# The prologue and unit 0 of a two-layer CIN kernel, rearranged

## What was changed

The half chunk of unit 0 goes into layer 1 as one plain fp32 matmul over its first 32 rows, without a cast and a subtraction; the parting of f0's half chunk moves to step 9 of unit 0. GpSimd does one gather of unit 1, then its lower parts of f1 and f0, and then unit 1's other three gathers. All that prepares unit 1 (pick, turns, products, parts, layer 1, hi and lo) stands at later steps of unit 0. The cast of f0 moves from step 1 to step 5. The fillers on TensorE are two narrow ones, six wide float32r ones, and two wide ones behind the first pick, in place of ten and four narrow ones. Three blocks of f1 are in flight, not two. ScalarE takes over a copy of the a rows, and its order in the prologue changes.

```diff
-AT_F1_LAST = 5
-F1_IN_FLIGHT = 2
+AT_F1_LAST = 3
+F1_IN_FLIGHT = 3
-AT_X_0 = 10
+AT_X_0 = 14
+AT_LO_Z_0 = {CHUNKS - 1: 23, LAST: 24}      # unit 0; others keep {3: 18, LAST: 20}
+AT_LAYER1_1 = [20, 21, 23, 26, 28]          # unit 0; others keep [17, 18, 19, 23, 25]
-AT_F0_HI = 1
+AT_F0_HI, AT_F0_PARTS = 5, 9
-AT_PICK = {1: 1}
-AT_X_HI = {1: 3}
-AT_X_LO = {1: 6}
-AT_TURN = {1: {9: 0, 10: 1, 12: 2, 14: 3, 16: LAST}}
-AT_A_COPY = {1: 7}
+AT_PICK = {1: 11}
+AT_X_HI = {1: 12}
+AT_X_LO = {1: 13}
+AT_TURN = {1: {15: 0, 16: 1, 18: 2, 20: 3, 22: LAST}}
+AT_A_COPY = {1: 14}
-AT_TURNED_PRODUCT = {1: [10, 12, 13, 15, 17]}
-AT_TURNED_HI_Z = {1: [12, 13, 15, 17, 18]}
+AT_TURNED_PRODUCT = {1: [16, 17, 19, 21, 22]}
+AT_TURNED_HI_Z = {1: [17, 19, 20, 22, 23]}
+FILL = (2, 6, 2)
...
 # GpSimd
             gather(0)
-            gather(1)
+            gather(1, [0])
             for c in F1_POOL:
...
             pool.wait_ge(f0_hi_done, 1)
             nc.gpsimd.tensor_tensor(f0_lo[:, :, :], f0[:, :, :], f0_hi[:, :, :].bitcast(f32),
                                     ALU.subtract).then_inc(f0_lo_done, 1)
+            gather(1, range(1, TILES))
             gather(2)
...
 # TensorE, layer1
                 if first and part == 0:
                     pe.wait_ge(f0_folded, 2)
-                    pe.wait_ge(f0_parted, 3)
+                    pe.wait_ge(f0_in, 16)
-                if c == LAST:
-                    pe.wait_ge(lo_z_done[LAST], part + 1)
+                if c == LAST and part < FIRST_PARTS:
+                    pe.wait_ge(products, product_at(part, c))
+                    done = nc.tensor.matmul(dst, f0s[0:FIELDS, :], z_first[0:FIELDS, c, cols], start=first, stop=last)
+                elif c == LAST:
+                    pe.wait_ge(f0_parted, 3)
+                    pe.wait_ge(lo_z_done[LAST], part + 1 - FIRST_PARTS)
                     done = nc.tensor.matmul(dst, f0p[:, :], tile_first(z_hi), start=first, stop=last)
...
+            def fill(n):
+
+                for _ in range(n):
+                    nc.tensor.matmul(y_ps[0][:, :], turns[:, 0, :], turns[:, 0:CHUNKS, :].rearrange("p c n -> p (c n)"),
+                                     start=True, stop=True)
...
             pe.wait_ge(eye_in, 16)
-            keep_warm(WARM[0], y_ps[0])
+            keep_warm(FILL[0], y_ps[0])
+            pe.wait_ge(turns_done, 1)
+            fill(FILL[1])
             pe.wait_ge(pick_done, 1)
             pick_first(0)
-            keep_warm(WARM[1], y_ps[0])
+            fill(FILL[2])
...
 # ScalarE
             upper_of_w1([0, 1])
             first_hi(0)
             upper_of_w1([2])
...
+            first_a(0)
             upper_of_w1([3])
             first_hi(1)
-            upper_z(0, LAST)
-            upper_of_w1([4, 5])
+            upper_of_w1([4])
+            first_a(1)
             hi(0)
+            upper_of_w1([5])
+            relu_1(0)
             upper_of_w1([6])
-            relu_1(0)
-            upper_z(1, LAST)
...
-                    if look and q == AT_HI:
+                    if look and q == (AT_HI if u else 26):
-                    if look and q == AT_RELU:
+                    if look and q == (AT_RELU if u else 28):
...
 # VectorE
-            nc.vector.tensor_copy(f0p[:, :], f0s).then_inc(f0_parted, 1)
...
+            def part_f0():
+                nc.vector.tensor_copy(f0p[:, :], f0s).then_inc(f0_parted, 1)
+                dve.wait_ge(f0_parted, 1)
+                for g in (1, 3):
...
-            lower_z(0, LAST)
             first_lo(1)
-            cols = slice(W // FIRST_PARTS, W)
-            nc.vector.tensor_copy(a_rows[:, cols], turn_ps[:, cols]).then_inc(a_copied[1], 1)
             lo(0)
             for c in FIRST_PRODUCTS:
                 product(1, c)
-            lower_z(1, LAST)
...
+                    if u == 0 and q == AT_F0_PARTS:
+                        part_f0()
...
-                    if look and q == AT_LO:
+                    if look and q == (AT_LO if u else 27):
-                    if look and q == AT_Z1:
+                    if look and q == (AT_Z1 if u else 30):
```

More of the change, by code:

```diff
@@ L320, in hi_z_to @@
         def hi_z_to(part, c):
-            if part < FIRST_PARTS:
-                return part + 1
-            return FIRST_PARTS + (part - FIRST_PARTS) * NC + c + 1
+            return (part - FIRST_PARTS) * NC + c + 1
         @block.sync
@@ L594, in _ @@
                         layer1(1, FIRST_LAYER1[AT_LAYER1_0.index(q)])
-                    if look and q in AT_LAYER1:
-                        layer1(part_of(u + 1), AT_LAYER1.index(q))
+                    at_layer1 = AT_LAYER1 if u else AT_LAYER1_1
+                    if look and q in at_layer1:
+                        layer1(part_of(u + 1), at_layer1.index(q))
                     if look and u + 1 in TURNED:
@@ L670, in upper_z @@
                 act.wait_ge(products, product_at(part, c))
-                if part > 0:
-                    act.wait_ge(cur_done, part)
-                nc.scalar.copy(z_hi[:, c, cols], (z if u else z_first)[:, c, cols]).then_inc(hi_z_done, 1)
+                act.wait_ge(cur_done, part)
+                nc.scalar.copy(z_hi[:, c, :], z[:, c, :]).then_inc(hi_z_done, 1)
             def hi(part):
@@ L729, in place_a, with first_a @@
                 nc.scalar.copy(turn_ps[:, :], a_rows[:, :]).then_inc(a_placed, 1)
+            def first_a(half):
+                act.wait_ge(x_lo_done, half + 1)
+                cols = slice(half * W // FIRST_PARTS, (half + 1) * W // FIRST_PARTS)
+                nc.scalar.copy(a_rows[:, cols], turn_ps[:, cols]).then_inc(a_copied[half], 1)
             upper_of_w1([0, 1])
@@ L733, in _ @@
             upper_of_w1([2])
-            act.wait_ge(x_lo_done, 1)
-            cols = slice(0, W // FIRST_PARTS)
-            nc.scalar.copy(a_rows[:, cols], turn_ps[:, cols]).then_inc(a_copied[0], 1)
+            first_a(0)
             upper_of_w1([3])
             first_hi(1)
-            upper_z(0, LAST)
-            upper_of_w1([4, 5])
+            upper_of_w1([4])
+            first_a(1)
             hi(0)
+            upper_of_w1([5])
+            relu_1(0)
             upper_of_w1([6])
-            relu_1(0)
-            upper_z(1, LAST)
             for u in range(UNITS):
@@ L844, in lower_z @@
                     half = slice(P // 2, P)
-                    made = nc.vector.tensor_tensor(z_hi[half, LAST, cols], (z if u else z_first)[half, LAST, cols],
-                                                   z_hi[half, LAST, cols].bitcast(f32), ALU.subtract)
+                    made = nc.vector.tensor_tensor(z_hi[half, LAST, :], z[half, LAST, :],
+                                                   z_hi[half, LAST, :].bitcast(f32), ALU.subtract)
                 else:
@@ L906, in _ @@
             nc.vector.tensor_tensor(f0[:, :, :], fa, fb, ALU.add).then_inc(f0_folded, 1)
-            nc.vector.tensor_copy(f0p[:, :], f0s).then_inc(f0_parted, 1)
             dve.wait_ge(f0_folded, 1)
             nc.vector.tensor_copy(f0[0:FIELDS, 0, :], fa[0:FIELDS, 0, :]).then_inc(f0_folded, 1)
[L910 to L914, removed]
+            def part_f0():
+                nc.vector.tensor_copy(f0p[:, :], f0s).then_inc(f0_parted, 1)
+                dve.wait_ge(f0_parted, 1)
+                for g in (1, 3):
+                    part = slice(g * FIELDS, (g + 1) * FIELDS)
+                    nc.vector.tensor_tensor(f0p[part, :], f0s[part, :], f0p[part, :].bitcast(f32),
+                                            ALU.subtract).then_inc(f0_parted, 1)
             def first_lo(half):
@@ L969, in _ @@
                     if look:
-                        for chunk in AT_LO_Z:
-                            if q == AT_LO_Z[chunk]:
+                        for chunk, at in (AT_LO_Z if u else AT_LO_Z_0).items():
+                            if q == at:
                                 lower_z(part_of(u + 1), chunk)
-                    if look and q == AT_LO:
+                    if look and q == (AT_LO if u else 27):
                         lo(part_of(u + 1))
-                    if look and q == AT_Z1:
+                    if look and q == (AT_Z1 if u else 30):
                         sum_1(part_of(u + 1))
```

## The computation

```python
e = stack([tbl_f[ids[:, f]] for f in range(32)], axis=1)      # 512 x 32 fields x 32
x0 = prev = e
for W in (filter_0, filter_1):                                # 1024 x 128, then 4096 x 128
    z = einsum('bhd,bmd->bhmd', x0, prev).reshape(b, h * m, d)
    prev = relu(einsum('bpd,pn->bnd', z, W[0])); outs.append(prev)
z = sum(concatenate(outs, axis=1), axis=-1)                   # 512 x 256
h = concatenate([z, dense_ctx], axis=1)
h = maximum(h @ W_top1 + b_top1, 0.0); h = maximum(h @ W_top2 + b_top2, 0.0)
y = h @ W_top3
```

## Baseline

| | before |
|---|---|
| median (range) of 3 runs | 146.87 us (146.85 to 147.97) |
| the profiled execution: its time, its span | 147.93 us, 146.4 us |
| spans of the eight cores | 141.3 to 146.4 us |
| busy in the span: TensorE, VectorE, GpSimd, ScalarE | 90%, 77%, 73%, 67% |
| granted TensorE clock, mean of a core | 0.933 to 0.971 |

### One profiled run, no edit

The page is one execution under the profiler, slowest core; times in us unless marked ns, Lnnn a source line. Parts: engine busy times, 40 slices in busy tenths (PEclk is TensorE's granted clock), DMA queues, the critical chain, the costliest instruction groups (busy, mean ns, idle before and its releaser), DMA issues.

```text
span 146.4 us, 2916 instructions; the slowest of 8 cores (141.3 to 146.4 us)
## 1 busy us (share of the span) xinstructions
PE 131.9 (90%) x598; PEld 109.2 (75%) x598; DVE 113.3 (77%) x322; ACT 97.8 (67%) x316; POOL 106.5 (73%) x76
## 2 busy tenths in 40 slices
PE   0669699995899979999999999999999999999794
PEld 0758687882688658888888888888888888788792
DVE  0161638783998999999998899999888799999510
ACT  3230447956666648999966889996688888884111
POOL 1775646772479987579999998999999998887000
PEclk9999999999689999999999999999999999999965
DMA  1857658301001222210012221000000000000000
GB/s 26 171 164 176 175 107 204 87 12 39 6 4 22 100 105 99 103 57 0 2 63 105 101 100 68 0 7 0 0 0 2 0 0 4 0 4 0 0 0 5
DMA packets 5811, 7.75 MB, mean 53 GB/s; under 512 B 1426, under 2 KB 2834, under 8 KB 5794
## 3 DMA queue, kind: packets, MB, share of 16 engines
q1 hardware_dynamic: 5282, 7.30, 17.3%
q0 software_dynamic: 512, 0.26, 1.3%
HBM read 7.30 MB, written 0.26 MB: 52 GB/s over the span
## 4 chain that ended last, share of the span: by engine, by line
PE 74%; DVE 12%; issue 10%; DMA 2%; ACT 0%; SPq 0%; DVEq 0%; ACTq 0%
PE y_ps L617 19%; PE y_ps L621 19%; PE y_ps L618 19%; PE cur_ps L549 3%; DVE scaled L990 3%; PE y_ps L651 2%; DMA ident<-eye 2%; DVE scaled L871 2%; DVE sums L871 1%; PE cur_ps L556 1%; PE cur_ps L554 1%; PE cur_ps L553 1%; PE y_ps L487 1%; PE turn_ps L470 1%; DVE z_hi L845 1%
## 5 line engine op out<-in xcount | busy, mean ns | idle before, releaser
L789 ACT ACTIVATE scaled<-y_ps,x 128x128 f32<-128x128 f32 x260 | 73.7, 376 | 14.4 <-PE y_ps L621 14.1
L990 DVE SCALAR_TENSOR_TENSOR scaled<-y_ps,x,scaled 128x128 f32<-128x128 f32 x252 | 69.5, 343 | 8.2 <-PE y_ps L621 7.1
L433 POOL TENSOR_TENSOR scaled<-scaled 128x1024 f32<-128x1024 f32 (+3 forms) x24 | 59.4, 2475 | 4.5 <-ACT scaled L789 2.2
L617 PE MATMUL y_ps<-f_hi,cur_hi 128*128 128x512 f32 x128 | 51.7, 404 | 2.7 <-DVE z L836 2.4
L621 PE MATMUL y_ps<-f_hi,cur_lo 128*128 128x512 f32 x128 | 50.6, 395 | 0.0
L618 PE MATMUL y_ps<-f_lo,cur_hi 128*128 128x512 f32 x128 | 50.6, 395 | 0.0
L617 PEld LDWEIGHTS y_ps<-f_hi,cur_hi 128*128 128x128 f32 x128 | 24.4, 191 | 8.6 <-issue 3.7
L621 PEld LDWEIGHTS y_ps<-f_hi,cur_lo 128*128 128x128 f32 x128 | 24.3, 190 | 5.4
L618 PEld LDWEIGHTS y_ps<-f_lo,cur_hi 128*128 128x128 f32 x128 | 24.3, 190 | 4.9
L392 POOL DMA_INDIRECT rows<-table,index x16 | 15.9, 996 | 4.6 <-issue 3.4
L401 POOL TENSOR_TENSOR z_lo<-z,z_hi 128x512 fp32r<-128x512 f32 x9 | 11.5, 1295 | 8.1 <-ACT z_hi L674 8.1
(11 more groups left out here) (76 smaller groups left out, 115.3 us busy)
## 6 DMA issues: line engine op xcount, KB each, us to landing
b_rows<-xt_dram SPq DMA_DIRECT2D x10, 256.0 KB
f_raw<-f SPq DMA_DIRECT2D x8, 256.0 KB, 2.8
wt_sb<-wt SPq DMA_DIRECT2D x2, 512.0 KB
w_sb<-w SPq DMA_DIRECT2D x1, 576.0 KB
a_rows<-xt_dram SPq DMA_DIRECT2D x2, 256.0 KB
rows<-table,index POOLq DMA_INDIRECT x16
xt_dram<-rows SPq DMA_DIRECT2D x4, 64.0 KB
ident<-eye SPq DMA_DIRECT2D x1, 64.0 KB, 3.1
```

The lines of the kernel that those rows point to most:

```text
L433: nc.gpsimd.tensor_tensor(t[:, :, 0:half, :], t[:, :, 0:half, :], t[:, :, n - half:n, :], ALU.add).then_inc(level_done, 1)
L617: nc.tensor.matmul(bank[:, :], hi, f1_hi[:, f1_block(c)], start=True, stop=False)
L789: mul = nc.scalar.mul(scaled_rows[:, first + r, :], y_bank(u * STEPS + q)[:, r * FEATS:(r + 1) * FEATS], x[:, u, j * FIELDS + h:j * FIELDS ...
L990: nc.vector.scalar_tensor_tensor(acc, y_bank(step)[:, r * FEATS:(r + 1) * FEATS], x[:, u, j * FIELDS + h:j * FIELDS + h + 1], acc, ALU.mul ...
```

## On the chip

Run time went up by 4.8%.

| | before | changed |
|---|---|---|
| median of 10 runs each, same chip | 146.94 us | 154.56 us |
| range | 145.81 to 154.88 us | 154.11 to 155.2 us |
| ratio, 95% interval | 1 | 1.0485, [1.0436, 1.0534] |
| profiled execution, slowest core | core 3, span 146.4 us | core 1, span 152.9 us |

The change makes the kernel 7.6 us slower.

What follows compares the result with a forecast made beforehand. TensorE was taken as busy 90% of the span, with the change acting where it still waits, in the prologue and unit 0. The sum was 146.87 - 1.0 - 0.5 + 0.2 = 145.6 us, range 143.4 to 147.8 us.

Steps and rivals of the forecast that it cites:

- Prologue: Before the first step: plain fp32 removes the half chunk's wait for a cast and a subtraction; 1.0 us gained.
- the 0.2 us that I counted: In layer 1 of the prologue: the half chunk's matmul takes about 0.2 us longer in plain fp32.
- Unit 0, first half: Steps 1 to 15: about 4 us to be had, less a new wait and part of the clock loss; net 0.5 us gained.
- 4 us to be had: Unit 0, steps 1 to 15: TensorE's 2.43 us wait for VectorE's product plus some 1.6 us at a lower clock.
- a new wait: At the pick of step 11: TensorE waits 2 to 3 us for three late gathers of unit 1.
- the clock loss: Unit 0, steps 1 to 15: matmuls at a lower clock after a wait, some 1.6 us before; part of it returns.
- End of unit 0: VectorE's z_lo of chunk 3 still meets POOL's tree at step 23, layer 1 ends at step 28; 0.2 us lost.
- The other side: Strongest slower case: gathers land 2 us later, TensorE's clock drops, another wait comes before unit 1; 148.3 us.

## Looking back

### Why the prediction was wrong

The prediction was 145.6 us, 143.4 to 147.8, with a chance of 0.19 for slower by over 1%. The kernel took 154.56 us against 146.94, a ratio of 1.0485.

**The main cause.** Unit 0 became 5.9 us longer on cores 0 to 3, which set the end, and 4.7 us longer on the others. Three of unit 1's gathers, issued behind a cast moved to step 5, kept TensorE waiting 2.7 to 2.8 us at unit 1's pick. The rest of unit 1's work, moved to later steps, made the last 16 steps of unit 0 over 3 us longer and gave little back before them on the cores that set the end. Putting parts back splits the 5.9 us on cores 0 to 3: with all of unit 1's gathers issued first again unit 0 took 37.75 us, not 40.2; with unit 1's other work at its old steps as well, 34.5; the kernel before took 34.3. The late gathers are thus 2.45 us of it, the later places 3.2, and the rest 0.2 (one profile of each kernel).

The whole times agree with that split but do not fix it. They were 152.2 us with the gathers first, 149.4 with the other work back too, and 147.95 for the kernel before beside them: about 2.4 us for the gathers (154.56 less 152.2), 2.8 for the places, and 1.5 for the new prologue, of which it is not certain that it is above zero, since its ratio of 1.0099 has an interval from 0.998 to 1.0217. That is 6.6 of the 7.6 us: the changed kernel was not run again beside them, and the kernel before took 1.0 us more there than beside the changed one, so the gathers may be up to 3.4 us. One of the four runs with the gathers first took 150.3 us; taken alone it would make it 4.3 us for the gathers and 0.9 for the places.

**Prologue, forecast 1.0 us gained.** This step failed. The forecast took the half chunk's matmul to start 0.9 us later than it could, for want of a cast and a subtraction. It could not have started sooner. On core 3 the subtraction was over at 20.33 us, and TensorE was in the other matmuls of layer 1, without a pause, until the half chunk's own start at 21.30:

```profile
18.83 2.82 PE L549 MATMUL cur_ps<-scaled,f 128*128 128x256 f32 x8
```

TensorE idled before that matmul for 4.7 us on core 5, for 0.16 and 0.21 us on two cores, and not at all on the other five. And fp32 cost more than the 0.2 us that I counted: at a granted clock of 1.00, in the second half of layer 1, the next matmul starts 0.62 us after the half chunk's on every core, where it was 0.11 us before. From the first pick to the first step the changed kernel takes 10.1 us in the mean of the cores, and the kernel before 10.0: nothing was gained there.

What was lost stands ahead of it. The first step started at 21.6 us in the mean, against 20.4 before, and the first pick at 11.5 us, not 10.4, since the gathers of unit 0 landed later. With two loads of f1 in flight again, and nothing else put back, the first pick started at 10.8 us and the first step at 20.8. After the fillers ended TensorE idled 3.0 us on core 1, whose picks then took 1.9 us where the kernel before took 1.1 (1.9 us was seen on five cores of the changed kernel and on two before). The granted clock on core 1 was 0.50 from 12 to 20 us, the lower of its two levels, against 1.00 and 0.58 for the two halves of that stretch before. What the fillers do was not tried by itself. I counted the waits inside the chain without asking what TensorE did meanwhile, and left out what feeds the chain.

**Unit 0, first half, forecast 4 us to be had less 2 to 3 us for a new wait and part of the clock loss, 0.5 us gained.** Measured, the first 16 steps became 2.0 us longer on cores 0 to 3 (18.7 to 20.7) and 1.4 us longer on cores 4 to 7 (17.0 to 18.5). The wait was forecast rightly in place, cause and size: three gathers stand behind a GpSimd subtraction that waits for ScalarE's cast, now at step 5; TensorE came to the pick at step 11 and waited 2.7 to 2.8 us on every core. With the cast alone put back, the wait was gone and unit 0 fell from 37.5 to 34.4 us on cores 4 to 7. The last of the three gathers landed 2.3 us after its issue began (core 4, 32.79 to 35.09 us), and the pick started 0.5 us later. The Trainium skill, page "DMA: Bandwidth & Descriptors", section "Anatomy of one DMA — SWDGE (gpsimd) path", puts the fixed part of such a transfer at about 2.0 us, most of it the receipt of the written data, and calls the making of descriptors a small part. The trace agrees with the 2.0 us; but issuing is no small part here, as GpSimd is busy for 0.94 to 0.98 us with each of these gathers.

The clock loss came on cores 0 to 3 alone: their granted clock in steps 11 to 16 was 0.64 to 0.76, and 1.00 on cores 4 to 7 after the same wait. Why the two groups differ in this is open.

The 4 us to be had is the step that failed. I read a wait of 2.43 us before, on a product of VectorE, as the price of unit 1's early turns. That was the wait on core 3; it was 0.85 to 2.4 us on cores 0 to 3 and 0.4 us on cores 4 to 7, and a clock below 1.00 was granted behind it on cores 0 and 3 only. What the later turns gave by themselves is seen on cores 4 to 7: steps 11 to 16 took 4.3 us, not 5.5, so 1.2 us. Moving unit 2's gathers out of that stretch in the kernel before, with the turns untouched, took core 3's wait down to 0.4 us, and steps 11 to 16 from 7.7 to 5.5 us on cores 0 to 3. The wait came from something else: while GpSimd issues a long row of gathers, ScalarE and VectorE on cores 0 to 3 get TensorE's results some microseconds late. Before, the row was of five gathers. The change made it eight. With the wait at the pick removed by the early cast, that row cost these cores the whole gain: steps 11 to 16 took 9.2 us, unit 0 still 39.8 us, and the kernel 154.9 us. In the changed kernel itself, where TensorE stood at the pick for part of the row, it idled 0 to 1.1 us in these steps, and most of their 6.4 us, against 4.3, goes with the lower clock.

**End of unit 0, forecast 0.2 us lost.** This step failed by its size, and it is the largest: the last 16 steps of unit 0 took 15.65 us before and 19.2 after, in the mean of the cores. I saw that VectorE's subtraction would meet GpSimd's tree, and counted nothing for it because it met it before. With the later places alone (all gathers first, against unit 1's work at its old steps), the last 16 steps lost 3.35 us on cores 4 to 7 and the first 16 gained 2.3; on cores 0 to 3 the last lost 3.8 and the first gained 0.6. Turns, products, two kinds of parts and layer 1 now follow each other closely, so each wait for a part of z stops TensorE, in order: it idled 3.0 us in these steps on cores 4 to 7, where it had idled 1.3.

The meeting with the tree is a term that I put at nothing. With the later places kept, and six gathers moved to between GpSimd's subtractions and the tree, so that the tree starts later, TensorE idled 0.6 us there and the last 16 steps took 16.05 us on cores 4 to 7, not 19.0. The same move in the kernel before brought 15.7 down to 13.8. The tree thus cost 3.0 us at the later places and 1.9 at the old ones: 1.1 of the 3.35 us lost. The other 2.2 (16.05 against 13.8) stay with the work itself, which now stands in fewer steps. The move also lets GpSimd's own subtractions run with no gather between them, and that was not tried apart.

**The other side as I wrote it**, 148.3 us, asked for gathers 2 us later than forecast, a clock drop, and a wait before unit 1. Only the clock drop came, and on four cores: the gathers landed at 35 us, as forecast, and TensorE did not idle right before unit 1's first step on any core. The loss came from a gain of 4 us that was not there and from waits inside the last 16 steps.

The Trainium skill, page "SBUF — State Buffer", section "Who interferes with whom", says that a VectorE instruction with two inputs in SBUF contends with a GpSimd instruction that reads SBUF, and that the port pair the two engines share is an exclusive lock. The runs agree: the subtraction of chunk 3, both of whose inputs are in SBUF, took 4.26 us before and 3.24 in the changed kernel while the tree ran, and ended 0.55 us after the tree's instruction in both (49.71 after 49.16 us, 56.65 after 56.10). It took 0.68 us once the tree stood behind it.

### What to carry to other kernels

A wait names the last link only. Before a change is credited with removing it, look at whether all cores have it: the wait of 2.4 us was 0.85 to 2.4 us on cores 0 to 3 and 0.4 us on cores 4 to 7, while unit 1's turns are on all of them. And look at what the engine that is to gain does meanwhile: the half chunk came late to a TensorE that was busy until then, so an earlier one gained nothing. Work that is made ready just in time has a price at both ends. Its transfers must be issued ahead of their use, here by 5.4 us (core 4, 30.28 to 35.64 us: the third of three issues begins 2.5 us after the first, the rows land 2.3 us later, and are used 0.55 us after that). And the chain behind it needs slack, since TensorE takes its instructions in order: each late part cost it 0.4 to 1.1 us. When a kernel's time is that of its slowest core, a gain on half of the cores (3.0 us by the early cast on four of them) is worth nothing until the other half has it too.

### What the runs showed of the hardware

**Results held back behind a row of gathers.** In the kernel with f0's cast put back, on cores 0 to 3 and not on 4 to 7, ScalarE and VectorE stood idle for 3.3 to 3.9 and 4.0 to 4.5 us on results of matmuls that the trace of core 1 records as started by 33.7 us. They went on together 2.4 to 3.3 us after the issue of the last of eight gathers began; on cores 4 to 7, whose traces have the landings, that gather landed 2.4 to 2.5 us after its issue began. The hold moved when the gathers moved, in two kernels: ScalarE then idled 4.7 to 5.1 and 3.1 to 3.5 us behind the six gathers on cores 0 to 3, and 1.8 and 1.1 us on cores 4 to 7. It also goes with the difference between the two groups of cores: in all 13 recorded executions of the changed kernel the median span of cores 0 to 3 is above that of cores 4 to 7, by 0.8 to 3.3 us. What holds the results is open. The traces of cores 0 to 3 lack a part of the semaphore records (1482 to 1506 of them in the changed kernel, against 1701 to 1703 on cores 4 to 7), which fits a releaser that reads "remote"; whether the hold would be there without the recording was not tried. The Trainium skill, page "NOTIFIC — the notification-queue block", section "7.1 Overflow: three behaviours, one of which stalls the engine", knows of a setting in which a full queue of such records stalls the engine that writes them; no run here shows whether that is the case.

**The price of a shared port.** On VectorE a 128x512 subtraction takes 0.68 us, or up to 4.26 us while GpSimd is in its tree; the 64x512 one 0.69 or 1.73 us in the rows shown.
